# Attention and top-2 experts on one core: a tile's address registers set ahead of its slots, attention values in two PSUM banks, routing steps a tile earlier, and a dispatch queue that waits for the set ahead of the last one

**Profiler page.** The page is one execution under the profiler, slowest core; times in us unless marked ns, Lnnn a source line. Parts: engine busy times, 40 slices in busy tenths (PEclk is TensorE's granted clock), DMA queues, the critical chain, the costliest instruction groups (busy, mean ns, idle before and its releaser), DMA issues.

```text
span 163.1 us, 4994 instructions
## 1 busy us (share of the span) xinstructions
PE 147.1 (90%) x1384; PEld 130.8 (80%) x1384; DVE 110.3 (68%) x447; ACT 113.7 (70%) x335; POOL 117.2 (72%) x190
## 2 busy tenths in 40 slices
PE   5888989998599999778999999999999999999870
PEld 5755736667486768668999999999999999999760
DVE  1799767868785679468988977757645445443593
ACT  3486997998775667439999787788788775676200
POOL 7523877787887878001998998889989888887720
PEclk9999999999999999999999999999999999999996
DMA  4659999968112661265555442100010000100994
GB/s 137 172 182 409 406 407 409 383 105 294 50 49 69 173 153 39 57 135 103 128 123 148 109 102 82 40 1 29 32 54 16 35 31 20 43 30 34 305 341 127
DMA packets 24649, 22.69 MB, mean 139 GB/s; under 512 B 5649, under 2 KB 18331, under 8 KB 24496
## 3 DMA queue, kind: packets, MB, share of 16 engines
q1 hardware_dynamic: 22096, 18.14, 36.9%
q0 software_dynamic: 2528, 4.24, 7.5%
HBM read 16.02 MB, written 7.32 MB: 143 GB/s over the span
## 4 chain that ended last, share of the span: by engine, by line
PE 56%; POOL 25%; issue 7%; DVE 5%; DMA 3%; ACT 0%; SPq 0%; POOLq 0%
PE pOO L1200 27%; POOL slots_dram L471 18%; PE pS L1187 7%; PE pS L1189 6%; PE pS L1188 6%; POOL tick L473 6%; PE pT L1155 3%; PE pS L976 3%; DVE xin L950 2%; DMA slots_dram<-rows,slotrow 2%; DVE xin L946 2%; DMA slots<-slots_dram 1%; PE pS L1027 1%; DVE xin L958 1%; PE pOO L999 1%
## 5 line engine op out<-in xcount | busy, mean ns | idle before, releaser
L610 ACT ACTIVATE xT<-pS,b1t 128x128 f32<-128x128 f32 x188 | 53.9, 376 | 20.0 <-PE pS L1189 20.0
L479 POOL DMA_INDIRECT pairs_dram<-ybuf,pair x47 | 47.7, 1015 | 21.7 <-DVE ybuf L902 12.0
L1200 PE MATMUL pOO<-w,xT 128*128 x376 | 51.7, 281 | 0.0
L1200 PEld LDWEIGHTS pOO<-w,xT 128*128 128x128 f32 x376 | 45.5, 192 | 0.0
L471 POOL DMA_INDIRECT slots_dram<-rows,slotrow x32 | 31.4, 980 | 13.8 <-POOL tick L473 8.9
L1187 PE MATMUL pS<-xT,w1hi 128*128 128x128 f16 x188 | 33.9, 219 | 0.9 <-DVE w L808 0.8
L902 DVE SCALAR_TENSOR_TENSOR ybuf<-pOO,unscale,b2t 128x128 f32<-128x128 f32 x47 | 16.5, 350 | 26.8 <-PE pOO L1200 26.8
L1188 PE MATMUL pS<-xT,w1hi 128*128 128x128 f16 x188 | 33.9, 219 | 0.0
L1189 PE MATMUL pS<-xT,w 128*128 128x128 f16 x188 | 33.9, 219 | 0.0
L1109 PEld LDWEIGHTS pOO<-v,probsT 128*128 128x128 f32 x144 | 17.8, 191 | 8.4 <-issue 4.8
L486 POOL MEMSET tick<- 128x480 f32 x42 | 22.4, 533 | 0.0
(11 more groups left out here) (150 smaller groups left out, 219.2 us busy)
## 6 DMA issues: line engine op xcount, KB each, us to landing
w<-in_L_ffn_W SPq DMA_DIRECT2D x8, 1024.0 KB, 14.8
slots<-slots_dram SPq DMA_DIRECT2D x47, 65.0 KB, 2.0
w<-pairs_dram SPq DMA_DIRECT2D x8, 256.0 KB, 4.0
slots_dram<-slots SPq DMA_DIRECT2D x16, 65.0 KB
xin<-in_L_attn_x SPq DMA_DIRECT2D x4, 256.0 KB, 3.1
b2t<-in_L_ffn_b SPq DMA_DIRECT2D x1, 1024.0 KB, 7.6
out<-xin SPq DMA_DIRECT2D x8, 128.0 KB, 1.9
pairs_dram<-ybuf,pair POOLq DMA_INDIRECT x47
```

The lines of the kernel that those rows point to most:

```text
L479: pool.indirect_dma_start(pairs_dram, bass.IndirectOffsetOnAxis(ap=pair[:, j:j + 1], axis=0), ybuf[:, j % NYB, :], None, bounds_check=NT * ...
L610: ins = nc.scalar.activation(hid[:, j % NHB, here], pA(j)[:, here], ACT.Relu, bias=bias_of[c])
L1200: ins = pe.matmul(pO[r % 2][:, 0:D], hid[:, r % NHB, c * P:(c + 1) * P], second_weights(r, c), start=(c == 0), stop=(c == NCH - 1))
```

**Starting point.**

| what | value |
|---|---|
| median of 3 runs | 165.02 us (164.83 to 165.47) |
| the profiled execution | 164.81 us, span 163.1 us |
| TensorE clock granted, mean | 0.992 |
| PE busy | 147.1 us, 90% |
| DVE / ACT / POOL busy | 110.3 / 113.7 / 117.2 us |

**Reference program.**

```python
x = L0_attn_x                                   # (2, 1024, 128)
xn = _layernorm(x, axis=-1)
# attention
k, q, v = (xn @ W.T + b  for Wk/bk, Wq/bq, Wv/bv)
attn = softmax(where(causal, q @ k.T * 128 ** -0.5, -inf))
a = attn @ v
# experts: 16, two for each row, 128 -> 512 -> 128
probs = softmax(xn @ Wr + br)
topv, topi = top_k(probs, 2)
gate = sum(one_hot(topi, 16) * topv)
h = relu(einsum('bsd,edh->bseh', xn, W1) + b1)
y = einsum('bseh,ehm->bsem', h, W2) + b2
return x + a + einsum('bse,bsem->bsm', gate, y)
```

**Change tried.**

- The memsets between the dispatch DMAs get a semaphore of their own, `spaced`. POOL no longer waits for a memset before the next DMA; before the memset of set n it waits for the memset of set n - 2.
- `attend(t)` writes `pO[BANK[t]]`, in turns of two banks with one exception (tiles 10 and 11 both use bank 0). It waits until the last user of that bank has been read, and, in bank 1, until DVE has read the routing result that was written there before. A routing matmul in `carry` waits for the values in bank 1 to be read. Tile 15 is now in bank 0.
- `ranks(1)` and `rank(1)` come before the loop. The other routing steps move: `ranks(2)` and `rank(2)` from step 1 to 2, `largest(3)` from 2 to 1, `choose(3)` from 4 to 3, `ranks(3)`, `rank(3)` and `tiles_of_experts` from 5 to 4, `experts_of_tiles` from 6 to 5, `first_rows`, `tile_rows` and `rows_of_tiles` from 7 to 6.
- The first four tiles of slots have a semaphore each. `pairs_of` keeps chunks of its own, PG, and its first call moves from ahead of the loop over the expert tiles into its iteration 1.
- `addresses(1)` and `addresses(2)` stand ahead of `slot_transpose(0)`; the last four matmuls of tile 15 are split around `slot_transpose(1)`.
- For the last expert tile, `result(44)` stands ahead of `hidden(46)`.

```diff
-    XG = [0, 2, 4, 8, 12, 24, 36, TILES]
+    XG = [0, 1, 2, 3, 4, 8, 12, 24, 36, TILES]
+
+    PG = [0, 4, 8, 12, 24, 36, TILES]
...
-    FIRST = 4
+
+    BANK = [0, 1, 0, 1, 0, 1, 0, 1, 0, 1, 0, 0, 1, 0, 1, 0]
+    RANKS2, RANKS3, ROWS, SUMS = 2, 4, 6, 10
+    FIRST, SECOND = 4, 6
...
-                    step(pool.memset(tick[:, 0, 0:256], 0.0))
+
+                    if sets >= 2:
+                        pool.wait_ge(spaced, sets - 1)
+                    pool.memset(tick[:, sets % 2, 0:256], 0.0).then_inc(spaced, 1)
+                    sets += 1
...
-                if t >= 1:
-                    pe.wait_ge(o_read, t)
+                bank_free(t)
+                weigh(t, 0, i + 1).then_inc(o_done, 1)
+
+            def bank_free(t):
+
+                same = [u for u in range(t) if BANK[u] == BANK[t]]
+                if same:
+                    pe.wait_ge(o_read, same[-1] + 1)
                 else:
 
                     pe.wait_ge(v_copied, NG)
-                weigh(t, 0, i + 1).then_inc(o_done, 1)
+                if BANK[t]:
+                    if t > RANKS3:
+                        pe.wait_ge(slotrow_done, 4)
+                        pe.wait_ge(total_read, 1)
+                    else:
+                        pe.wait_ge(slotrow_done, 3 if t > RANKS2 else 2)
+                    if t > ROWS:
+                        pe.wait_ge(erow_done, 1)
+                        pe.wait_ge(words_done, 1)
+                    if t > SUMS:
+                        pe.wait_ge(scale_done, 1)
...
+                if t in (RANKS2, RANKS3, ROWS, SUMS):
+                    pe.wait_ge(o_read, [u for u in range(t + 1) if BANK[u] == 1][-1] + 1)
...
             weigh(NT - 1, 0, FIRST)
+
+            addresses(1)
+            addresses(2)
             slot_transpose(0)
+            weigh(NT - 1, FIRST, SECOND)
             slot_transpose(1)
-            weigh(NT - 1, FIRST, TB).then_inc(o_done, 1)
+            weigh(NT - 1, SECOND, TB).then_inc(o_done, 1)
             for j in range(TILES):
+                if j == TILES - 1:
+
+                    result(j - 2)
                 hidden(j)
-                if j >= 2:
+                if 2 <= j < TILES - 1:
                     result(j - 2)
                 for i in range(j + AHEAD if j else 2, min(j + AHEAD + 1, TILES)):
                     slot_transpose(i)
-                addresses(j + 1)
+                if j >= 2:
+                    addresses(j + 1)
```

More of the change, by code:

```diff
@@ L465, in _ @@
             pool.wait_ge(xn_pool, 2)
+            sets = 0
             for g in range(NG):
@@ L841, in _ @@
             row_max(2)
+            rank(1)
             choose(2)
@@ L851, in _ @@
                     row_max(t + 3)
-                if t == 0:
-                    rank(1)
                 if t == 1:
+                    largest(3)
+                if t == RANKS2:
                     rank(2)
-                if t == 2:
-                    largest(3)
-                if t == 4:
+                if t == RANKS2 + 1:
                     choose(3)
-                if t == 5:
+                if t == RANKS3:
                     rank(3)
                     tiles_of_experts()
-                if t == 6:
+                if t == RANKS3 + 1:
                     experts_of_tiles()
-                if t == 7:
+                if t == ROWS:
                     rows_of_tiles()
@@ L878, in pairs_of @@
             def pairs_of(n):
-                here = slice(XG[n], XG[n + 1])
-                dve.wait_ge(slots_in[n], 16 * (XG[n + 1] - XG[n]))
+                here = slice(PG[n], PG[n + 1])
+                for m, a in enumerate(XG[:-1]):
+                    if PG[n] <= a < PG[n + 1]:
+                        dve.wait_ge(slots_in[m], 16 * (XG[m + 1] - a))
                 step(dve.tensor_tensor(second[:, here], slots_i[:, here, D + 1], erow[:, here], ALU.not_equal))
@@ L926, in _ @@
                     slot_parts(i)
-                if j + 1 in XG[1:-1]:
-                    pairs_of(XG.index(j + 1))
+                if j == 1:
+                    pairs_of(0)
+                if j + 1 in PG[1:-1]:
+                    pairs_of(PG.index(j + 1))
                 for e in LOW_LATE.get(j, ()):
@@ L1115, in carry @@
                 bank = pO[1]
-                if t < 2:
-                    ranks(t + 1)
-                if t == 5:
+                if t in (RANKS2, RANKS3, ROWS, SUMS):
+                    pe.wait_ge(o_read, [u for u in range(t + 1) if BANK[u] == 1][-1] + 1)
+                if t == RANKS2:
+                    ranks(2)
+                if t == RANKS3:
                     ranks(3)
-                if t == 7:
+                if t == ROWS:
                     pe.wait_ge(total_read, 1)
                     tile_rows(bank)
-                if t == 10:
+                if t == SUMS:
                     pe.wait_ge(erow_done, 1)
@@ L1132, in _ @@
             scores(2)
+            ranks(1)
             project_qk(5)
```

16 lines of the change are left out of this document (9 added, 7 removed).

**Effect.** Run time went down by 2.6%.

| | before | after |
|---|---|---|
| median (6 runs each, on one chip) | 165.37 us (164.83 to 165.81) | 161.06 us (160.87 to 161.50) |
| the profiled execution | 164.81 us, span 163.1 us | 161.34 us, span 159.6 us |
| PE busy | 147.1 us, 90% | 147.3 us, 92% |

The ratio is 0.9742, with a 95% interval from 0.9718 to 0.9765: 161.0 was forecast, within 159.9 to 163.0. The whole trace of after starts 0.3 late (its first dispatch DMA at 14.87, before's at 14.58), which every later time of it contains.

What follows compares the result with a forecast made beforehand. Slots set the experts' start, attention 1.7 us behind, then PE's tiles and DVE's combining. `hidden(2)` 4.5 earlier less 0.5 at the end gives 4.0: 165.02 to 161.0 us, range 159.9 to 163.0, about 0.8 likely.

Steps and rivals of the forecast that it cites:

- Dispatch, 3.6: POOL's dispatch DMAs: 0.17 idle before each instead of 0.287, last one 3.6 us earlier, SP's slot loads from 63.2.
- Attention, 1.7: PE's attention: two banks take away waits for `attended`, so its end comes 1.7 us earlier, 66.4 instead of 68.1.
- the three short waits behind ... go: PE's three short waits for `attended` behind tile 6's values disappear, some 0.6 us in sum.
- 0.4 for `tile_rows`: In attention, `tile_rows` on PE waits 0.4 us for `first_rows` on DVE, about 45.1 against 44.7.
- Addresses, 0.95: Moving register instructions ahead of the first slot transpose removes PE's 0.17 and 0.78 us before `hidden(1)` and `hidden(2)`.
- Their price is not in the trace: No row times the 11 moved register instructions on PE; nearest rows bound them, 0.16 us each taken.
- The 0.2 that was to stick out before the transpose: About 0.2 us of the moved register instructions outlasts attention's last values, putting tile 0's transpose at 66.6.
- `hidden(2)` 0.80 behind `hidden(1)`: Start of the experts on PE: `hidden(1)` at 68.65, tile 4's transpose at about 69.35, `hidden(2)` at 69.45.
- The end, 0.5: Last expert tile: `result(44)` ahead of `hidden(46)` makes y 46 and DVE's combining 0.5 us late, bounds 0 and 0.95.
- 4.5 - 0.5: Whole kernel: `hidden(2)` starts 4.5 us earlier than 73.96, less 0.5 lost at the end, 4.0 gained.

Runs made afterwards that it cites:

- The kernel with the helpful parts together: Against the changed kernel: routing at steps 5 and 7, table's load behind step 12's values, slots of tiles 4 to 7 in three parts; 159.69 us, ratio 0.9639.

**Why the prediction was right.**

**Dispatch, 3.6: right.** 0.17 per DMA was forecast, 0.165 came; SP near 63.2 against 63.01; the y rows, the same two instructions on the same queue, were the right row to take. That slots would no longer set the start was right too, with more room than thought for tile 0 (landed at 64.90, its transpose at 67.23) and less for tile 7: one of SP's loads took 1.48 to issue, so it landed at 69.91 and not at 68.9, only 0.3 before tile 4's transpose, which needs the chunk.

**Attention, 1.7: too much, 0.9 by the trace** (68.1 to 67.2), or 1.2 without the 0.3 of the later start. The point-by-point part held: transposes forecast at 41.5, found at 41.69; tile 6's values at 43.0 and 43.03; 0.4 for `tile_rows` and 0.41. What failed is "the three short waits behind ... go" as the end of the account. They went, but the load of the table, covered before by PE's own lateness, and the waits behind it stuck out by 0.60. With the 0.3 of the later start that makes up the 0.8 between 66.4 and 67.2. A second thing is hidden in the sum: the forecast worked the bank and the moved routing out as one gain, and the move had no term of its own. The bank alone frees tile 6's values; the move only costs, 1.1 us.

**Addresses, 0.95: right**, 1.1 on the chip and 0.98 of waits. "Their price is not in the trace" was wrong: PE's queue has rows of them. Before `hidden(2)` in before:

```profile
L1171 PEldq FUSED_REGOPS  x5: 74/74/157, 72.9 to 73.5; - x5
L1174 PEldq FUSED_REGOPS  x1: 74/74/74, 73.6 to 73.6; - x1
L1174 PEldq ALU_OP  x1: 32/32/32, 73.8 to 73.8; - x1
```

The seven fill the wait that the profile put down to `low`. In after the eleven stand from 65.4 to 67.1 and end just ahead of the first slot transpose, 0.15 each where 0.16 was taken. The 0.2 that was to stick out before the transpose is not in after, where PE had waited 0.60 a little earlier, but it is in the four kernels with the load moved (0.17 to 0.20 of idle time).

**`hidden(2)` 0.80 behind `hidden(1)`: too short.** It was 1.11, and 1.08 to 1.09 in the kernels where tile 4 had its slots' semaphore to itself, so it was not the landing; the transpose of tile 4 stands 0.95 to 0.96 behind `hidden(1)` in all of them. It waits for `slot_parts(2)`, as the forecast said, and in after DVE has the second half of that here:

```profile
69.78 0.29 DVE L904 TENSOR_TENSOR xT<-pT,xT 128x128 f16<-128x128 f32 x1
```

That is done at 70.07, 2.84 behind the first slot transpose, where 2.75 was taken (69.35 against 66.6); from there 0.15 passed to tile 4's transpose and 0.15 more to `hidden(2)`, where the forecast had 0.1 in all. The kernel with the helpful parts together has the same 0.15 (68.52 to 68.67).

**The end, 0.5: mis-sized.** The last y is 0.55 later, as worked out, but the path from it was not the only one. POOL's closing drain, which no view of the chain shows, ended the program before; of 0.5 only 0.1 was felt. The prediction had no term for it.

**The sum.** 4.5 - 0.5 was forecast. The trace gives 3.59 - 0.11, that is 3.5: of the missing 0.9 at `hidden(2)`, 0.3 is the late start, 0.3 attention's end (0.5 late beyond the start, less the 0.2 that did not stick out), 0.3 the third tile's distance, and the end gave 0.4 back. Two errors of opposite sign, and a median of after that lies 0.3 below its profiled execution while that of before lies above its own, made the 161.0 look better than its parts: that it met 161.06 so closely is luck, that it lay within its range is not. Why before's runs spread upwards (164.8 to 165.8) wasn't settled.

**What to carry to other kernels.**

Before two edits are sold together, price each as if the other were there: here the second bank brought all that attention gained, and the routing steps moved with it cost a quarter of what the whole change brought. An engine that was late may have covered register loads, passed waits and closing work at no cost; when it gets faster, look in its queue for what stands beside the wait that went. And at the end of a program follow each engine's last instruction, not only the stores.

**What was not expected of the hardware.**

- After POOL's last indirect DMA the closing drain ended 7.5 us behind that DMA's start in three kernels (155.32 to 162.84, 151.42 to 158.94, 151.37 to 158.90), and 7.6 behind it in the one without the last five sends (143.62 to 151.25).
- Three traces in which PE waited 1.97 to 1.98 us show the granted clock at the lower level behind it, for some 3 to 4 us; windows of the kernel with one bank but for tile 15:

```profile
42.00:44.00 2.00, 2.00 (x13) 0.57 0.13 40
44.00:46.00 2.00, 2.00 (x11) 0.58 0.21 67
```

  Before's own wait of 1.80 was followed by full clock in its trace. The runs of the kernel with one bank spread over 2.3 us, those with two banks and the routing later over 0.6; that the clock makes the difference is likely and not shown.
- A load of the table of experts into PE's registers takes 0.78 us of its queue, a wait for a semaphore that has long come some 0.1 (four from 64.0 to 64.5), and an address register instruction 0.15 (eleven from 65.4 to 67.1). The profile puts the idle time that they cause down to another engine's copy.
